# A graph layer and a transformer block on one core: who halves the weights, and when

### Which function is being tuned?

```python
N, D, E = 1250, 512, 41250
# graph layer
w = sigmoid(edge_attr @ conf_w.T + conf_b)[:, 0]
norm = dis[row] * dis[col] * w             # dis = 1/sqrt(degree)
x = x + (zeros.at[col].add(layernorm(x)[row] * norm[:, None])) @ lin_w.T + lin_b
# block, on z = layernorm(x)
idx_s, idx_t = argmax of the router's two softmaxes over 4 experts, from the mean of z
s = spatial_expert(ln_s(z), idx_s)          # 8 heads of 64, unmasked
t = ln_t(z) + temporal_expert(ln_t(z), idx_t)   # causal
z = z + cross_attention(s, t)
x = x + z + gelu(ln_mlp(z) @ w1.T + b1) @ w2.T + b2
```

### What was edited?

The layer's low weights are made by VectorE in one instruction, after the base table, and no longer by GpSimd in two; ScalarE makes the high ones after tile 2 of x and not after tile 4. TensorE declares the key ring free at its start. ScalarE reads a tile of x's product at group 10 and not 8 of its round. In the first norm the high half of the second normed copy (`xt`) is made by VectorE in four whole instructions after the first weights, and its low half by GpSimd after the split of SPV. ScalarE makes the features of batch 2 in one piece behind the router's exponential. GpSimd splits UP0, UP1 and UP2 before its share of the third attention and not after it. In the second norm VectorE makes the high half of batch 1 too, and ScalarE places batch 2's root and normalisation between the feature blocks of batch 1.

```diff
--- before.py
+++ after.py
@@ -41,7 +41,7 @@
 XT_BANKS = [2048, 2560, 3072, 3584]
 Y_STEP = EC // NT
 Y_EVERY = 6
-Y_READ = 8
+Y_READ = 10
 WS = 64.0
 ES = 32768.0
 ROUND = 12582912.0
@@ -497,7 +497,6 @@
             sp.dma_start(x2[0:FULL], x0_d[0:FULL]).then_inc(x0_in, 16)
             sp.dma_start(x2[FULL:TP], x0_d[FULL:TP]).then_inc(x0_in, 16)
             load(CRO, A["cr_ow"])
-            sp.wait_ge(accT_free, TBASE["CRO"] + 2)
             sp.dma_start(bb[1][:, :], A["dn_b"].broadcast_to([128, D])).then_inc(rows_in["DN"], 16)
             for j in range(4):
                 load(UP0 + j, A["up_w"][j])
@@ -552,14 +551,6 @@
                 link(g.tensor_tensor(lo, w_in, hi, ALU.subtract))
                 pool.sem_inc(w_taken, 1)
                 pool.sem_inc(w_split, 1)
-
-
-            pool.wait_ge(w_loaded, 16)
-            pool.wait_ge(lin_high, 1)
-            link(g.tensor_scalar(w_in, w_in, WS, 1.0, ALU.mult, ALU.mult))
-            link(g.tensor_tensor(WL[0], w_in, WH[0], ALU.subtract))
-            pool.sem_inc(w_taken, 1)
-            pool.sem_inc(w_split, 1)
 
             pool.wait_ge(deg_read, 1)
             link(g.tensor_scalar(linked[:, :], deg[:, :], 0.0, None, ALU.is_gt))
@@ -603,11 +594,6 @@
                 pool.wait_ge(xr_in[i], 32)
                 for t in range(s, e):
                     g.tensor_tensor(xb[:, t, :], xb[:, t, :], bb[0][0:TP, :], ALU.add).then_inc(xb_ready, 1)
-            for i, (s, e) in enumerate(BATCHES):
-                for m in range(KD):
-                    pool.wait_ge(xt_high, KD * i + m + 1)
-                    at = slice(TP * s, TP * e)
-                    g.tensor_tensor(xt[1][:, m, at], xt32[m][:, at], xt[0][:, m, at], ALU.subtract).then_inc(xt_low, 1)
             pool.sem_inc(w_split, 1)
             split(SPQ)
             pool.wait_ge(spilled, 192)
@@ -617,6 +603,9 @@
             link(g.memset(v_one[:, :, :, HD:HD + 2], 1.0))
             pool.sem_inc(rows_zeroed, 1)
             split(SPV)
+            for m in range(KD):
+                pool.wait_ge(xt_high, m + 1)
+                g.tensor_tensor(xt[1][:, m, :], xt32[m], xt[0][:, m, :], ALU.subtract).then_inc(xt_low, 1)
             pool.wait_ge(accT_done, TBASE["SPV"])
             split(SPO)
             attention(0)
@@ -644,13 +633,13 @@
                 last = g.tensor_tensor(x2[:, t, :], x2[:, t, :], bb[0][0:TP, :], ALU.add)
             link(last)
             pool.sem_inc(x0b_ready, 1)
-            attention(2)
             pool.wait_ge(accF_done, FBASE["CRQ"] + 4)
             split(UP0)
             pool.wait_ge(accF_done, FBASE["CRK"] + 4)
             split(UP0 + 1)
             pool.wait_ge(accT_done, TBASE["CRV"] + NT)
             split(UP0 + 2)
+            attention(2)
             pool.wait_ge(accT_done, TBASE["CRO"] + NT)
             pool.wait_ge(zT_dve, 24)
             split(UP0 + 3)
@@ -703,6 +692,7 @@
                     last.then_inc(y_done, Y_STEP)
 
             mm_(DEG, zeros[:, :], iota[:, 0:NT], start=True, stop=False)
+            pe.sem_inc(hot_free, RING)
             pe.wait_ge(hi_ready, 1)
             degrees(0)
             degrees(1)
@@ -722,7 +712,6 @@
             degrees(9)
             mm_(DEG, zeros[:, :], iota[:, 0:NT], start=False, stop=True).then_inc(deg_done, 1)
 
-            pe.sem_inc(hot_free, RING)
             pe.wait_ge(xT_low, NT)
             pe.wait_ge(w_split, 1)
             pe.wait_ge(table_ready, 1)
@@ -1009,7 +998,7 @@
             attention(0, False, "SPV", SPV, xn, FB["SPQ"] + 4 + 2)
             pe.wait_ge(att[0]["oT_taken"], GROUPS)
             feature_product("SPO", SPO, at_)
-            pe.wait_ge(xt_low, 3 * KD)
+            pe.wait_ge(xt_low, KD)
             feature_product("TMK", TMK, xt)
             feature_product("TMQ", TMQ, xt)
             attention(1, True, "TMV", TMV, xt, FB["TMQ"] + 4 + 2)
@@ -1084,7 +1073,7 @@
                     act.wait_ge(x_scale, 2)
                 if t + 3 < NT:
                     normalise(t + 3)
-                if t == 4:
+                if t == 2:
                     act.wait_ge(w_loaded, 16)
                     a_(WH[0], w_in, ACT.Copy, scale=WS).then_inc(lin_high, 1)
                 if t == 5:
@@ -1133,10 +1122,10 @@
                 for t in range(s, e):
                     a_(x0[:, t, :], x1[:, t, :], ACT.Identity, scale=rstd2[:, 0, t:t + 1], bias=nmr[:, t:t + 1]).then_inc(x0_ready, 1)
 
-            def first_features(i, blocks=range(KD)):
+            def first_features(i):
                 s, e = BATCHES[i]
                 at = slice(TP * s, TP * e)
-                for m in blocks:
+                for m in range(KD):
                     act.wait_ge(zT_done, KD * i + m + 1)
                     for dst, weight in ((xs32[m], 0), (xt32[m], 2)):
                         last = a_(dst[:, at], PS[:, TURN_BANKS[m]:TURN_BANKS[m] + TP * (e - s)], ACT.Identity,
@@ -1158,10 +1147,9 @@
             a_(idle, zero_col[0:1, :], ACT.Gelu)
             act.wait_ge(r_hid, 1)
             a_(hid[:, :], PS[:, O_BANK:O_BANK + 1], ACT.Gelu, bias=rb1[:, :]).then_inc(r_gelu, 1)
-            first_features(2, range(1))
             act.wait_ge(r_max, 1)
             a_(rt[0:1, 1, :], rt[0:1, 0, :], ACT.Exp, bias=rt[0:1, 2, 0:1], accum_out=rt[0:1, 2, 1:2]).then_inc(r_exp, 1)
-            first_features(2, range(1, KD))
+            first_features(2)
 
             act.sem_inc(accF_read, 2)
 
@@ -1180,15 +1168,18 @@
                 s, e = BATCHES[i]
                 root(rstd[:, s:e], rstd[:, s:e])
                 act.wait_ge(nmr_ready, i + 4)
-                for t in range(s, e):
+                normal_sums(i)
+
+            def normal_sums(i):
+                for t in range(*BATCHES[i]):
                     if t != Z2_DVE:
                         a_(z2[:, t, :], x2[:, t, :], ACT.Identity, scale=rstd[:, t:t + 1], bias=nmr[:, t:t + 1]).then_inc(z2_act, 1)
 
-            def last_features(i):
+            def last_features(i, blocks=range(KD)):
                 s, e = BATCHES[i]
-                for m in range(KD):
+                for m in blocks:
                     act.wait_ge(zT_done, 12 + KD * i + m + 1)
-                    for dst in (xs32[m], h2[0][:, m, :])[0:2 if i else 1]:
+                    for dst in (xs32[m], h2[0][:, m, :])[0:2 if i == 2 else 1]:
                         last = a_(dst[:, TP * s:TP * e], PS[:, TURN_BANKS[m]:TURN_BANKS[m] + TP * (e - s)], ACT.Identity,
                                   scale=norms[:, 4, m:m + 1], bias=norms[:, 5, m:m + 1])
                     last.then_inc(zT_act, 1)
@@ -1275,9 +1266,16 @@
             read_features("CRQ", q_b[:, 2, :], scale=0.125 / WS)
             read_features("CRK", cr_b[:, 1, :])
             attention(2)
-            for i in range(3):
-                last_norm(i)
-                last_features(i)
+            last_norm(0)
+            last_features(0)
+            last_norm(1)
+            last_features(1, range(1))
+            root(rstd[:, 8:NT], rstd[:, 8:NT])
+            last_features(1, range(1, 2))
+            act.wait_ge(nmr_ready, 6)
+            normal_sums(2)
+            last_features(1, range(2, KD))
+            last_features(2)
             act.wait_ge(zT_dve, 24)
             for j in range(4):
                 read_features(f"UP{j}", up_b[:, 4 * j:4 * j + 4], fn=ACT.Gelu)
@@ -1403,6 +1401,10 @@
             x_low(3)
             x_low(4)
             base_table()
+            dve.wait_ge(lin_high, 1)
+            link(v.scalar_tensor_tensor(WL[0], w_in, WS, WH[0], ALU.mult, ALU.subtract))
+            dve.sem_inc(w_taken, 1)
+            dve.sem_inc(w_split, 1)
 
             def weights():
                 dve.wait_ge(ew_ready, 1)
@@ -1423,6 +1425,7 @@
             dve.wait_ge(adj_zeroed, ZERO_DVE + 1)
             dve.wait_ge(table_ready, 1)
             dve.wait_ge(hot_free, RING)
+            dve.wait_ge(lo_ready, HOT_PARTS)
             dve.sem_inc(added, 1)
             dve.sem_inc(moved, 1)
             edges = dve.value_load(passes[0:1, 0:1], min_val=EC, max_val=EC * ((N - 1) // WIN + 1))
@@ -1501,7 +1504,6 @@
                 dve.wait_ge(zT_act, KD * i + m + 1)
                 link(v.tensor_copy(xn[0][:, m, at], xs32[m][:, at]))
                 v.tensor_tensor(xn[1][:, m, at], xs32[m][:, at], xn[0][:, m, at], ALU.subtract).then_inc(zT_dve, 1)
-                v.tensor_copy(xt[0][:, m, at], xt32[m][:, at]).then_inc(xt_high, 1)
 
             for j in range(3):
                 low_part(j)
@@ -1550,6 +1552,8 @@
                 first_weights(k)
             dve.wait_ge(keys_split, KD)
             dve.sem_inc(w_taken, 1)
+            for m in range(KD):
+                v.tensor_copy(xt[0][:, m, :], xt32[m]).then_inc(xt_high, 1)
 
             dve.wait_ge(spb_in, 32)
             dve.wait_ge(tmb_in, 16)
@@ -1662,10 +1666,10 @@
 
             dve.wait_ge(spilled, 192)
             split_features("SPK", k2)
-            dve.wait_ge(xt_low, 3 * KD)
             split_features("SPQ", q2)
```

(3 more changed lines are left out.)

### What does the profiler show before the change?

How to read it: one execution, slowest core, us unless ns; L and a number is a source line. 1 busy time by engine, 2 the same in 40 slices (tenths; PEclk the granted TensorE clock), 3 DMA queues, 4 the chain that set the end, 5 groups by cost and what they waited for, 6 DMA issues and landing times.

```text
span 1570.8 us, 37693 instructions
## 1 busy us (share of the span) xinstructions
PE 1454.6 (93%) x15322; PEld 900.8 (57%) x15322; DVE 1091.3 (69%) x1634; ACT 801.4 (51%) x1099; POOL 404.5 (26%) x233
## 2 busy tenths in 40 slices
PE   5899898799999999899999989999999998699998
PEld 4877566454656556454555555446566565355665
DVE  8899856466888987453777849569898875556200
ACT  4388733223887878312577751247878783421000
POOL 0210132340212122530011243511212126395100
PEclk9999999799999999999999999999999998899999
DMA  5000221310000000110000000310000001402000
GB/s 125 1 2 2 54 72 53 103 58 1 2 3 2 3 3 2 55 61 1 1 3 3 2 28 27 92 35 3 2 2 3 2 2 54 119 0 81 13 26 26
DMA packets 12669, 44.22 MB, mean 28 GB/s; under 512 B 3740, under 2 KB 3990, under 8 KB 9205
## 3 DMA queue, kind: packets, MB, share of 16 engines
q1 hardware_dynamic: 11207, 39.47, 8.3%
q10 hardware_dynamic: 1308, 2.56, 0.7%
HBM read 34.35 MB, written 7.68 MB: 27 GB/s over the span
## 4 chain that ended last, share of the span: by engine, by line
PE 72%; DVE 14%; issue 7%; ACT 5%; POOL 1%; DVEq 1%; DMA 0%; ACTq 0%; POOLq 0%
PE PS L758 20%; PE PS L897 8%; PE PS L914 8%; PE PS L792 7%; PE PS L773 5%; PE PS L973 4%; PE PS L804 4%; PE PS L734 3%; DVE arena L1583 3%; PE PS L977 3%; PE PS L975 3%; ACT arena L1222 2%; PE PS L899 2%; DVE arena L1573 1%; DVE arena L1444 1%
## 5 line engine op out<-in xcount | busy, mean ns | idle before, releaser
L1583 DVE TENSOR_REDUCE arena<-PS 128x2 f32<-128x1024 f32 (+7 forms) x316 | 313.1, 997 | 32.6 <-PE PS L914 25.2
L758 PE MATMUL PS<-arena 128*128 128x512 f16 (+1 forms) x1728 | 316.0, 345 | 15.0 <-DVE arena L1544 8.9
L1213 ACT ACTIVATE arena<-PS 128x1024 f32<-128x1024 f32 (+4 forms) x324 | 266.4, 822 | 113.0 <-PE PS L899 82.4
L588 POOL TENSOR_TENSOR arena<-arena 128x708 f16<-128x708 f32 (+9 forms) x81 | 136.3, 1683 | 680.0 <-ACT arena L1222 680.0
L1573 DVE TENSOR_TENSOR arena<-arena 128x708 f16<-128x708 f32 (+7 forms) x243 | 239.6, 986 | 61.7 <-ACT arena L1222 59.0
L1222 ACT ACTIVATE arena<-arena 128x1024 f16<-128x1024 f32 (+4 forms) x324 | 275.4, 851 | 0.0
L758 PEld LDWEIGHTS PS<-arena 128*128 x1728 | 170.5, 99 | 160.2 <-issue 25.9
L973 PEld LDWEIGHTS PS<-arena 128*128 128x128 f16 (+1 forms) x2040 | 183.3, 97 | 122.0 <-issue 90.5
L973 PE MATMUL PS<-arena 128*128 128x65 f16 (+1 forms) x2040 | 220.6, 195 | 24.9 <-DVE arena L1618 13.8
L897 PE MATMUL PS<-arena 64*128 64x354 f16 (+8 forms) x1944 | 218.3, 330 | 2.3 <-ACT arena L1230 2.1
L975 PE MATMUL PS<-arena 128*128 128x64 f16 (+1 forms) x2040 | 218.2, 192 | 0.0
(11 more groups left out here) (216 smaller groups left out, 1729.6 us busy)
## 6 DMA issues: line engine op xcount, KB each, us to landing
arena<-x_spill SPq DMA_DIRECT2D x2, 2240.0 KB
arena<-in_tm_w SPq DMA_DIRECT2D x4, 1024.0 KB, 4.8
arena<-in_up_w SPq DMA_DIRECT2D x4, 1024.0 KB, 4.9
arena<-in_dn_w SPq DMA_DIRECT2D x4, 1024.0 KB, 4.8
x_spill<-arena SPq DMA_DIRECT2D x4, 896.0 KB
arena<-in_cr_w SPq DMA_DIRECT2D x3, 1024.0 KB, 4.8
out<-arena SPq DMA_DIRECT2D x10, 250.0 KB
arena<-in_x ACTq DMA_DIRECT2D x2, 1120.0 KB
```

The costliest lines, as they stand in the source:

```text
L758: last = mm_(PS[:, b * ACC + s:b * ACC + e], w[:, k, ds(m * 128, 128)], v[:, k, s:e], start=(k == 0 and i == 0), stop=(k == KD - 1 and i = ...
L1213: a_(e32[u % 3][0:rows_, :, 0:e - s], PS[0:rows_, at:at + 1024].rearrange("p (h c) -> p h c", h=2)[:, :, 0:e - s], ACT.Exp).then_inc(S["ex ...
L1583: v.tensor_reduce(part_max[g % 2][0:rows_, :, t - CHUNKS[c][0], r], PS[0:rows_, at0:at0 + 1024].rearrange("p (h c) -> p h c", h=2)[:, :, 0 ...
```

### What were the times without the change?

| what | value |
|---|---|
| median of three runs | 1574.2 us |
| profiled execution, its own time | 1572.61 us |
| its span | 1570.8 us |
| TensorE (PE) busy | 1454.6 us (93%) |
| VectorE (DVE) busy | 1091.3 us (69%) |
| ScalarE (ACT) busy | 801.4 us (51%) |
| GpSimd (POOL) busy | 404.5 us (26%) |
| 0 to 71 us, ahead of the edge loop | PE busy 45.60 us, DVE 58.32 us, POOL 9.51 us |
| 71 to 190 us, the edge loop | PE busy 107.77 us, DVE 117.07 us |
| 190 to 292 us, adjacency product and first norm | PE busy 86.33 us, granted clock 0.87 |
| 1012 to 1307 us, third attention | PE busy 280.61 us, POOL 68.44 us |
| 1307 to 1358 us, cross product and second norm | PE busy 36.34 us, DVE 34.79 us, granted clock 0.83 |
| POOL's subtraction for the layer's low weights | 44.52 us, for 4.18 us |
| ACT's copy for the layer's high weights | 40.40 us, for 1.90 us |
| POOL's splits of three FFN units | between 1302.88 and 1337.51 us |

### What happened to the run time?

The kernel now needs 0.64% less time.

The changed kernel takes 1563.95 us (median of four runs, 1562.52 to 1566.65), the kernel before 1574.32 us (four runs, 1573.83 to 1574.78). The ratio is 0.9936, with a 95% interval of 0.9923 to 0.9949: 10.4 us faster. The profiled execution took 1562.52 us, with a span of 1560.7 us, TensorE busy for 1451.7 us of it (1454.6 us before), DVE for 1090.1 us and GpSimd for 400.6 us. All engines do nearly the same work as before (TensorE's count of 15322 matmuls is the same); what changed is when.

What follows compares the result with a forecast made beforehand. The prediction took TensorE to bound the kernel nearly throughout, with the change acting in the gaps. Its terms, 3 + 3.5 + 7.6 - 1.5 = 12.6 us gained, gave 1561.6 us, range 1554 to 1569 us.

Steps and rivals of the forecast that it cites:

- the first norm: First norm: 2.7 us let through by the last summed tile plus 0.8 us at the last batch, 3.5 us gained.
- the second norm: Second norm: no FFN splits beside DVE and ScalarE's activations reordered, 3.8 us each, 7.6 us gained together.
- The splits: Second norm: without GpSimd's FFN split stretching a copy, tile 7 is summed 3.8 us sooner.
- ScalarE's new order: Second norm: eight activations become four, with the last root and last tile between them, 3.8 us gained.
- The loss in the third attention: Start of the third attention: FFN splits run into DVE's first low halves, 1.5 us lost.
- Ahead of the edge loop: Before the edge loop: halving moved from GpSimd to DVE, less DVE's cost and ScalarE's delay, leaves some 1.3 us gained.
- The build of source keys: Ahead of the edge loop: 6.07 us beside GpSimd's weight subtraction, 2.31 us without, so 3.8 us given back.
- the halving: Ahead of the edge loop: halving the weights on DVE costs it about 2.2 us.
- ScalarE's weight copy: Ahead of the edge loop: the 1.9 us copy, two tiles earlier, delays DVE's x halves by about as much.
- ten keys made ahead of the edge loop: Ahead of the edge loop: with the ring free, DVE makes ten keys while formerly idle, about 1.7 us gained.
- ScalarE's later reading of x's product: Edge loop: reading x's product later is worth nearly nothing.
- The copies moved out of the last batch: First norm: twelve copies moved behind the first weights, with four subtractions, free 4 us, of which 2.7 us get through.

### Why the prediction came out right in total, and where its terms were off

The forecast was 1561.6 us, 12.6 us less than before, in a range of 1554 to 1569 us; measured were 1563.95 us, 10.4 us less. The main cause of the outcome is the second norm: its stage, from the first cross product to the FFN, fell from 50.63 to 42.43 us. Most of that is that GpSimd no longer splits FFN weights beside DVE there. With those splits put back where they were, the stage took 48.62 us; with ScalarE's old order put back instead, 44.86 us; with both, 51.26 us. Where the splits moved to, they lost about 2.6 us: from 10 to 60 us after the third attention's start TensorE was idle for 4.49 to 4.71 us in three traces with all three splits ahead of it and for 5.62 us in a fourth, and for 2.01 us in all three with them behind, the one before the change among them. The attention as a whole took 301.48 to 305.04 us in those four traces, and 299.11, 297.38 and 297.56 us in those three; the rest of the difference is a wait of 1.0 us ahead of any FFN split, and TensorE's granted clock.

That the total came so near is in part luck. The edge loop gave 2.35 us by another part of the change than the one to which the forecast had given 1.7 us, and what the first norm fell short of was partly made up by the loop and the second norm. Between the first and the third attention 1.10 us more were gained that no term names; 0.9 of them are the same products from SPO on in 78.36 and not 79.28 us, at a granted clock of 0.98 and not 0.97.

- The second norm was forecast at -7.6 us and came at -8.2 us; the mechanism was right, the two halves were mis-sized. The splits were put at 3.8 us, which is the one stretched copy (4.28 us beside GpSimd, 0.41 us alone). The subtraction ahead of it was stretched too, from 0.68 to 2.25 us, and the forecast left it out. The sum of tile 7, on which batch 1 waits, moved forward by 5.4 us, and with the splits alone put back the stage is 6.2 us longer. ScalarE's new order was put at 3.8 us and is worth 2.8 us, from batch 1's normalisation to the FFN in every trace.
- The loss in the third attention, where GpSimd's FFN splits meet DVE's first low halves, was forecast at 1.5 us. The mechanism was right and the size too small: the attention grew by 2.4 us between the two traces, and TensorE's idle time by 2.6 us. The forecast named only the low halves (1.22 us alone, up to 3.43 us beside the split of UP2). It missed the small copy of the negated maxima, on which the first scores wait: 0.18 us alone, 1.76 us beside UP1's split, and 3.00 us with UP2's split alone put back.
- Ahead of the edge loop, 1.3 us were forecast and 1.54 us came. The build of source keys fell from 6.07 to 2.33 us, the base table's last subtraction from 2.08 to 0.50 us, and the halving cost DVE 2.29 us; these terms were sized well. ScalarE's weight copy, two tiles earlier, was put at a delay of 1.9 us for DVE, and DVE came to its next step 1.27 us later (41.89 and not 40.62 us).
- The step that failed is the next one: that ten keys made ahead of the edge loop are worth 1.7 us and ScalarE's later reading of x's product nearly nothing. It is the other way round. With the ring freed late again the loop took 116.11 us, as against 116.25 us; with the reading at group 8 again it took 119.40 us. DVE makes keys at most two groups ahead of TensorE (ten buffers, five keys a group), so the keys made early are followed by a wait for TensorE of 3.92 us. The reading instead held ScalarE for 0.7 us in each of ten rounds, 7.2 us in all, and with it the keys that ScalarE makes. The trace before the change had that wait, with "issue" as its cause, and the forecast passed it over.
- The first norm was forecast at -3.5 us and came at -1.84 us. The forecast read a subtraction as 1.49 us beside GpSimd and 0.78 us alone, but the two have different sizes: the one of 500 columns took 1.49 us beside GpSimd and 0.68 us alone, the one of 250 columns 0.78 us beside GpSimd and 0.42 us alone. That changes the sum little; two things were mis-sized in it. TensorE was to end the last summed tile at 267.7 us; it ended at 268.6 us before the change, and DVE, at 270.33 us, was late by 1.75 us only. And TensorE took 7.05 us for that tile after the change, with a granted clock of 0.94, as against 6.66 us at 1.00. Tile 9's sum thus came 4.36 us earlier, of which 3.89 us were owed to the front. The rest, 1.3 us, came through the router: its exponential no longer stands behind two feature activations, and the choice of experts is out at 279.70 and not 285.32 us. The copies moved out of the last batch gave nothing of their own, because the first weights' landing is now what DVE waits for (1.90 us).
- Two costs were not in the sum. The first attention took 298.93 us, as against 297.22 us. GpSimd's low halves of the second normed copy (13.4 us for four) push its split of SPO to 342.4 us, into DVE's halves of SPQ, one of which took 5.09 us where it takes 1.46 us alone. No kernel isolates what this costs. With the splits alone put back the same instruction took 5.09 us too and the attention 297.84 us, only 0.6 us more than before the change, so the collision alone does not explain the 1.7 us, and the same code gave up to 301.53 us; the cause stays open. The FFN's up products took 104.42 us and not 103.57 us, at a granted clock of 0.98 and not 0.99, for the same work.

The Trainium skill, page "SBUF — State Buffer", section "SBUF: two separate sides", calls the SBUF port pair that VectorE and GpSimd share "an **exclusive lock**, not a bandwidth split": of two instructions that need it, the one that starts first holds it for its whole length. The traces agree. The eight-element copy held for 3.00 us ended at 1043.00 us, and GpSimd's subtraction had run from 1038.90 to 1042.96 us. The order of starting shows ahead of the third attention: in the changed kernel DVE's scaling of 1250 columns started at 998.51 us, behind GpSimd's subtraction of 998.38 us, and took 4.61 us; with the FFN splits put back it started at 999.36 us, ahead of GpSimd's 999.45 us, and took 0.81 us, while GpSimd's subtraction took 4.64 us and not 4.07 us.

### What carries over to other kernels?

Where DVE's copies and GpSimd's long two-operand instructions meet, cost the meeting by where GpSimd's instruction ends and not by a factor, and ask which small DVE instruction on the critical chain falls into it. Moving such work costs again where it lands: here 6.2 us were gained and about 2.6 us lost, or more where TensorE's clock fell behind the new waits. With one of the three splits left where it had been the median was 3.5 us lower still, though its four runs overlap with those of the changed kernel. The edge loop gained from a wait removed in every round and not from a head start, so count instructions in a window of its middle before crediting a prefill.

### What did the runs show that was not expected?

An instruction's length beside GpSimd follows the other's end and not its own size: the same copy of 8 elements a partition took 0.18, 1.76, 2.90 and 3.00 us. Related to that, the kernels with splits ahead of the third attention scatter more than the kernel before: 1562.5 to 1566.7 us for the changed one in four runs, 1564.1 to 1575.1 us in ten with ScalarE's order put back, as against 1572.4 to 1576.2 us in 24 runs of the kernel before. With the splits behind the attention, four runs lay within 1.4 us, but ten of the kernel with both parts put back spread over 5.7 us, so the splits alone do not explain the scatter. It goes along with TensorE's mean granted clock: with ScalarE's order put back, the fastest run took 1564.12 us at 0.982 and the slowest 1575.13 us at 0.975, and 0.007 of TensorE's 1450 us of busy time is, by estimate, 10 of those 11 us. In two traces the clock fell in the third attention right behind TensorE's new waits: to 0.50 for 3 us with UP2's split put back, and to 0.62 and 0.61 with the reading at group 8, where TensorE was busy 3.5 us longer for the same products. Why it falls in some runs of a kernel and not in others stays open.
